# A residual pair of conditioned layers: W and the first two batches loaded as whole rows and turned by TensorE

## The edit

- W is loaded by one DMA in whole rows of 512 floats, behind the two column loads, and x of batches 0 and 1 by one DMA each in whole rows. TensorE turns them: the rows are the weights, 32 columns at a time, the identity moves, and the four 32-column groups write four quarters of the partitions of xt_ps. ScalarE and VectorE read W from there (hi part, square, lo part); VectorE copies x from there.
- Styles and norms have cond_t or style_sq as weights of 32 columns (batches) and 128 columns of affine_t or w_sq moving; VectorE turns the results in 32x32 blocks. The tables are 32 batches wide.
- The 6 unused products with the identity (12 records) ahead of the first decoder products are gone.
- The turn of batch 1 and make_u(6) now come ahead of early tile (1,0); the turns of U go between the passes of early tile (1,2); early tile (1,3) goes to a bank of y_ps, between the product of batch 2 with U and its ranks.
- The late steps begin one batch later; x1 of batch 2 is copied by VectorE; VectorE turns all of batch 3 before the lo parts of batch 2.

```diff
--- before.py
+++ after.py
@@ -32,7 +32,7 @@
     U_BANKS = -(-K // KB)
     EARLY = 2
     LATE = [(e, t) for e in range(EARLY) for t in range(NT)]
-    STACK_STEPS = [EARLY + e * (NT + 1) for e in range(EARLY)]
+    STACK_STEPS = [EARLY + 1 + e * (NT + 1) for e in range(EARLY)]
     TILE_STEPS = [STACK_STEPS[e] + 1 + t for e, t in LATE]
     HALVES = (slice(0, S // 2), slice(S // 2, S))
     END_OPS = 3
@@ -70,12 +70,9 @@
         va_stat = [sb(f"va_stat{n}", [P, C], fp32r) for n in range(EARLY)]
         w_hi = sb("w_hi", [P, CT, C], fp32r)
         w_lo = sb("w_lo", [P, CT, C], fp32r)
-        style_sq = sb("style_sq", [P, CT, B])
-        var = sb("var", [P, CT, B])
-        inv = sb("inv", [P, CT, B])
-        newton = sb("newton", [P, CT, B])
-        d_tab = sb("d_tab", [P, CT, B])
-        s_tab = sb("s_tab", [P, CT, B])
+        style_sq = sb("style_sq", [P, CT, BG])
+        d_tab = sb("d_tab", [P, CT, BG])
+        s_tab = sb("s_tab", [P, CT, BG])
         u_last = sb("u_last", [P, B])
         x_blocks = [sb(f"x_blocks{n}", [P, TB, RUN]) for n in range(2)]
         xt_early = [sb(f"xt_early{n}", [P, CT, S]) for n in range(EARLY)]
@@ -86,10 +83,13 @@
         y = sb("y", [P, NT, S])
         z_blocks = [sb(f"z_blocks{n}", [P, TB, RUN]) for n in range(2)]
 
-        w_blocks = z_blocks[0]
+        w_rows = z_blocks[0][:, :, :].rearrange("p (t n) k -> p t (n k)", t=NT)
+        early_rows = [buf[:, :, :].rearrange("p (t n) k -> p t (n k)", t=NT) for buf in x_blocks]
         v_raw = z_blocks[1][:, 0:4, :].rearrange("p n k -> p (n k)")
         v_perm = z_blocks[1][:, 4:8, :].rearrange("p n k -> p (n k)")
-        w_t, w_sq = x1t[1], x1t[0]
+        turned = [z_blocks[1][:, 8 + n, :] for n in range(2)]
+        var, inv, newton = (z_blocks[1][:, 10 + n, :].rearrange("p (c b) -> p c b", c=CT) for n in range(3))
+        w_sq = x1t[0]
         affine_rows = y[:, 0:MT, :].rearrange("p a (t m) -> p (a t) m", m=MU)
         affine_t = y[:, MT:2 * MT, :]
 
@@ -134,6 +134,7 @@
         affine_turned = sem("affine_turned")
         affine_kept = sem("affine_kept")
         style_done = sem("style_done")
+        style_turned = sem("style_turned")
         s_ready = sem("s_ready")
         s_squared = sem("s_squared")
         w_turned = sem("w_turned")
@@ -141,6 +142,7 @@
         w_lo_done = sem("w_lo_done")
         w_squared = sem("w_squared")
         norm_done = sem("norm_done")
+        norm_turned = sem("norm_turned")
         norm_step = sem("norm_step")
         root_ready = sem("root_ready")
         d_ready = sem("d_ready")
@@ -162,6 +164,7 @@
         early_y_done = sem("early_y_done")
         early_y_kept = sem("early_y_kept")
         early_y_moved = sem("early_y_moved")
+        rows_turned = sem("rows_turned")
         xt_turned = sem("xt_turned")
         xt_copied = sem("xt_copied")
         h_done = sem("h_done")
@@ -195,16 +198,26 @@
 
         x_v = x.rearrange("b (n r) (a k) -> b a r n k", r=Q, a=QUADS)
         out_v = out.rearrange("b (n r) (a k) -> b a r n k", r=Q, a=QUADS)
-        w_v = weight.rearrange("(n r) (a k) -> a r n k", r=Q, a=QUADS)
+        w_v = weight.rearrange("(t p) c -> p t c", p=P)
+        early_v = x.rearrange("b (t p) c -> b p t c", p=P)
         affine_v = affine_w.rearrange("(x p) m -> p x m", p=P)
         dec_v = w_dec.rearrange("(m p) n -> p m n", p=P)
         dec_blocks = dec_v[:, :, 0:C * K].rearrange("p m (a t h n) -> p m a h t n", a=QUADS, t=CT, n=CHUNK)
         bdec_v = b_dec[0:C * K].rearrange("(a t j k) -> a j t k", a=QUADS, t=CT, k=K)
+        def by_row(o_cols):
+            return o_cols.rearrange("p (x t r) -> p x t r", x=QUADS, t=NT)
+
+        def by_tile(o_cols):
+            return o_cols.rearrange("p (t x r) -> p x t r", x=QUADS, t=NT)
+
         quads = [slice(a * Q, (a + 1) * Q) for a in range(QUADS)]
 
         def run_steps(eng, step):
             for b in range(EARLY, B):
                 step(b, last=b == B - 1)
+
+        def early_bank(e, t):
+            return y_ps[1][:, :] if (e, t) == LATE[-1] else xt_ps[:, t, :]
 
         def store_half(eng, b, m, some_quads):
             part = slice(m * TB // 2, (m + 1) * TB // 2)
@@ -234,12 +247,12 @@
 
             eng.dma_start(cond_rows[:, :], cond).then_inc(cond_loaded, 16)
             eng.dma_start(affine_rows, affine_v).then_inc(affine_loaded, 16)
-            load_x(0)
-            eng.wait_ge(weight_loaded, 16 * QUADS)
+            eng.dma_start(early_rows[0], early_v[0]).then_inc(x_loaded[0], 16)
+            eng.wait_ge(weight_loaded, 16)
             for q in range(CHUNKS):
                 load_dec(q)
-                if q == 4:
-                    load_x(1)
+                if q == 3:
+                    eng.dma_start(early_rows[1], early_v[1]).then_inc(x_loaded[1], 16)
 
             eng.wait_ge(dec_loaded[(CHUNKS - 2) % DEC_BUFS][MT - 1], 16 * ((CHUNKS - 2) // DEC_BUFS + 1))
             load_x(EARLY)
@@ -279,12 +292,11 @@
 
         @block.scalar
         def _(eng):
-            for a in range(QUADS):
-                eng.dma_start(w_blocks[quads[a], :, :], w_v[a]).then_inc(weight_loaded, 16)
             eng.dma_start(col_rows[0:CT, :].rearrange("c (a j) -> c a j", a=QUADS),
                           affine_b.rearrange("(a c j) -> c a j", a=QUADS, c=CT)).then_inc(cols_loaded, 16)
             eng.dma_start(col_rows[CT:2 * CT, :].rearrange("c (a j) -> c a j", a=QUADS),
                           bias.rearrange("(a c j) -> c a j", a=QUADS, c=CT)).then_inc(cols_loaded, 16)
+            eng.dma_start(w_rows, w_v).then_inc(weight_loaded, 16)
 
             eng.wait_ge(cond_zeroed, 1)
             eng.wait_ge(small_turned, 1)
@@ -293,9 +305,7 @@
 
             for m in range(MT):
                 eng.wait_ge(affine_turned, m + 1)
-                eng.activation(affine_t[:, m, :].rearrange("m (t a j) -> m a t j", t=CT, a=QUADS),
-                               y_ps[m][:, :].rearrange("m (a t j) -> m a t j", t=CT, a=QUADS),
-                               ACT.Identity).then_inc(affine_kept, 1)
+                eng.activation(affine_t[:, m, :], y_ps[m][:, :], ACT.Identity).then_inc(affine_kept, 1)
             eng.wait_ge(v_zeroed, 1)
             for g in range(4):
                 eng.dma_start(v_raw[g * GR:g * GR + K, :], v_mat).then_inc(v_loaded, 16)
@@ -303,10 +313,11 @@
 
             def keep_w(c):
                 eng.wait_ge(w_turned, c + 1)
-                eng.activation(w_hi[:, c, :], w_t[:, c, :], ACT.Identity).then_inc(w_hi_done, 1)
+                eng.activation(by_tile(w_hi[:, c, :]), by_row(xt_ps[:, c, :]), ACT.Identity).then_inc(w_hi_done, 1)
 
             def square_w(c):
-                eng.activation(w_sq[:, c, :], w_t[:, c, :], ACT.Square).then_inc(w_squared, 1)
+                eng.wait_ge(w_lo_done, c + 1)
+                eng.activation(w_sq[:, c, :], xt_ps[:, c, :], ACT.Square).then_inc(w_squared, 1)
 
             def split_early_x(b, c):
                 eng.wait_ge(xt_turned, CT * b + c + 1)
@@ -325,13 +336,15 @@
                 if e == 1 and t == 0:
                     eng.wait_ge(u_made, 6)
                 eng.wait_ge(early_y_done, NT * e + t + 1)
-                eng.activation(late_y[1][t] if e else y[:, t, :], xt_ps[:, t, :], ACT.Identity,
+                eng.activation(late_y[1][t] if e else y[:, t, :], early_bank(e, t), ACT.Identity,
                                bias=cols[:, CT + t:CT + t + 1], scale=d_tab[:, t, e:e + 1]).then_inc(early_y_kept, 1)
 
             def copy_xt(b, c0):
                 eng.wait_ge(xt_turned, CT * b + c0 + 2)
                 if b == EARLY:
-                    eng.wait_ge(early_y_kept, NT * (EARLY - 1) + c0 + 2)
+                    eng.wait_ge(early_y_kept, NT * EARLY - 2 if c0 == 0 else NT * EARLY - 1)
+                if b == EARLY + 1:
+                    eng.wait_ge(x1_kept, c0 + 2)
                 if b > EARLY:
                     eng.wait_ge(xm_lo_done, CT * (b - 1) + c0 + 2)
                 eng.activation(xt_ps[:, c0:c0 + 2, :], xt[b % 2][:, c0:c0 + 2, :], ACT.Identity).then_inc(xt_copied, 2)
@@ -361,8 +374,14 @@
                 eng.activation(y[:, t, :], y_ps[t % 2][:, :], ACT.Identity, bias=cols[:, CT + t:CT + t + 1],
                                scale=d_tab[:, t, b:b + 1]).then_inc(y_scaled, 1)
 
-            for c in range(CT):
-                keep_w(c)
+            keep_w(0)
+            keep_w(1)
+            square_w(0)
+            keep_w(2)
+            square_w(1)
+            keep_w(3)
+            square_w(2)
+            square_w(3)
             split_early_x(0, 0)
             eng.wait_ge(bdec_zeroed, 1)
             for g in range(4):
@@ -371,8 +390,6 @@
             for c in range(1, CT):
                 split_early_x(0, c)
             keep_rows(0)
-            for c in range(CT):
-                square_w(c)
             keep_rows(1)
             eng.wait_ge(v_ordered, 1)
             eng.activation(v_stat[:, :], v_perm[:, :], ACT.Identity).then_inc(v_hi_done, 1)
```

(129 more changed lines are left out.)

## The computation

```python
# x (16, 512, 512), mu = w = cond (16, 256), W_dec (256, 513 * 30), V (30, 512)
U = (mu @ W_dec + b_dec).reshape(B, 513, 30)
param = einsum('bik,kj->bij', U, V)
x = x + einsum('bsd,bde->bse', x, param[:, :-1]) + param[:, -1][:, None]

styles = w @ (affine_w / 16).T + affine_b                  # (16, 512)
ws = weight[None] * styles[:, None, :]
dcoefs = rsqrt(sum(ws * ws, axis=2) + 1e-8)                # (16, 512)
y = einsum('blc,oc->blo', x * styles[:, None, :], weight) * dcoefs[:, None, :]
x = x + clip(y + bias, -256, 256)
```

## Baseline

| | before |
|---|---|
| median of 3 runs | 289.05 us (288.19 to 292.02) |
| the profiled execution | 290.41 us, its span 288.6 us |
| mean granted TensorE clock | 0.969 |
| TensorE products, busy | 257.4 us (89%) |
| VectorE / ScalarE / GpSimd busy | 175.2 / 190.1 / 119.9 us |
| HBM read, written | 34.44 MB, 16.78 MB |

### One profiled run, no edit

How to read it: one execution, slowest core, us unless ns; L and a number is a source line. 1 busy time by engine, 2 the same in 40 slices (tenths; PEclk the granted TensorE clock), 3 DMA queues, 4 the chain that set the end, 5 groups by cost and what they waited for, 6 DMA issues and landing times.

```text
span 288.6 us, 4543 instructions
## 1 busy us (share of the span) xinstructions
PE 257.4 (89%) x1615; PEld 195.5 (68%) x1615; DVE 175.2 (61%) x323; ACT 190.1 (66%) x303; POOL 119.9 (42%) x134
## 2 busy tenths in 40 slices
PE   0399999796959869999999999999999999999991
PEld 0284855344837648787878777787878787878880
DVE  0265320610675287878786949796969787772443
ACT  0356352470474598979797869978778788797430
POOL 4001000003000525565748473748485757555750
PEclk9999799999977998999999999999999999999997
DMA  7999999999707704857566584699392925073555
GB/s 197 235 336 384 384 312 271 380 316 196 162 11 148 145 1 102 191 122 170 127 168 145 149 167 126 132 251 240 107 210 85 236 56 140 8 187 104 148 148 145
DMA packets 79867, 51.52 MB, mean 179 GB/s; under 512 B 3420, under 2 KB 79724, under 8 KB 79844
## 3 DMA queue, kind: packets, MB, share of 16 engines
q1 hardware_dynamic: 75568, 49.31, 66.2%
q10 hardware_dynamic: 4276, 1.92, 2.6%
HBM read 34.44 MB, written 16.78 MB: 177 GB/s over the span
## 4 chain that ended last, share of the span: by engine, by line
PE 79%; DMA 8%; ACT 6%; DVE 2%; issue 1%; ACTq 1%; SPq 1%; POOLq 0%; POOL 0%
PE y_ps L837 18%; PE y_ps L838 17%; PE y_ps L839 17%; DMA dec<-in_L_cond_W_dec_dram 6%; PE h_ps L785 5%; PE xt_ps L808 4%; PE y_ps L777 4%; DMA col_rows<-in_L_cond_bias_dram 3%; PE xt_ps L837 3%; PE xt_ps L839 2%; PE xt_ps L838 2%; PE r_ps L877 1%; PE r_ps L761 1%; ACT xm_hi L427 1%; ACT h_stack L343 1%
## 5 line engine op out<-in xcount | busy, mean ns | idle before, releaser
L837 PE MATMUL y_ps<-xm_hi,w_hi 128*128 128x512 f32 (+1 forms) x224 | 90.9, 406 | 4.7 <-ACT y L361 3.9
L838 PE MATMUL y_ps<-xm_lo,w_hi 128*128 128x512 f32 (+1 forms) x224 | 89.3, 399 | 0.0
L839 PE MATMUL y_ps<-xm_hi,w_lo 128*128 128x512 f32 (+1 forms) x224 | 89.1, 398 | 0.0
L717 POOL TENSOR_TENSOR y<-y,x1t 128x512 f32<-128x512 f32 x54 | 70.0, 1296 | 8.0
L711 POOL TENSOR_SCALAR y<-y 128x512 f32<-128x512 f32 x54 | 33.2, 615 | 87.6 <-ACT y L361 87.6
L506 DVE SCALAR_TENSOR_TENSOR xm_lo<-xt_ps,s_tab,xm_hi 128x512 fp32r<-128x512 f32 x56 | 40.8, 747 | 43.0 <-ACT xm_hi L427 43.0
L361 ACT ACTIVATE y<-y_ps,cols,d_tab 128x512 f32<-128x512 f32 x55 | 42.7, 780 | 29.4 <-PE y_ps L839 28.9
L837 PEld LDWEIGHTS y_ps<-xm_hi,w_hi 128*128 128x128 f32 x224 | 43.0, 192 | 17.9 <-ACT y L361 5.4
L839 PEld LDWEIGHTS y_ps<-xm_hi,w_lo 128*128 128x128 f32 x224 | 43.0, 192 | 9.5
L838 PEld LDWEIGHTS y_ps<-xm_lo,w_hi 128*128 128x128 f32 x224 | 43.1, 192 | 8.8
L527 DVE STREAM_TRANSPOSE z_blocks<-y 128x512 f32<-128x512 f32 x54 | 36.2, 686 | 7.0 <-POOL y L717 6.9
(11 more groups left out here) (117 smaller groups left out, 247.8 us busy)
## 6 DMA issues: line engine op xcount, KB each, us to landing
x_blocks<-in_x_dram SPq DMA_DIRECT2D x64, 256.0 KB, 4.7
dec<-in_L_cond_W_dec_dram SPq DMA_DIRECT2D x16, 960.0 KB, 12.2
out_dram<-z_blocks SPq DMA_DIRECT2D x52, 256.0 KB, 4.1
z_blocks<-in_L_cond_weight_dram ACTq DMA_DIRECT2D x4, 256.0 KB, 6.4
out_dram<-u_rows SPq DMA_DIRECT2D x4, 256.0 KB, 4.6
out_dram<-xt_early SPq DMA_DIRECT2D x4, 256.0 KB, 4.1
y<-in_L_cond_affine_w_dram SPq DMA_DIRECT2D x1, 512.0 KB, 5.0
out_dram<-z_blocks SPq DMA_DIRECT2D x4, 128.0 KB, 2.7
```

Of the source, the lines that this page charges most:

```text
L717: eng.tensor_tensor(y[:, t, :], y[:, t, :], x1t[b % 2][:, t, :], ALU.add).then_inc(z_ready, 1)
L837: eng.matmul(bank[:, cols], w_hi[:, c, out_cols], xm_hi[b % 2][:, c, cols], start=c == 0, stop=False)
L838: eng.matmul(bank[:, cols], w_hi[:, c, out_cols], xm_lo[b % 2][:, c, cols], start=False, stop=False)
L839: last = eng.matmul(bank[:, cols], w_lo[:, c, out_cols], xm_hi[b % 2][:, c, cols], start=False, stop=c == CT - 1)
```

## A guess before measuring

Bound by TensorE waiting for the decoder matrix until 68.8 us, with no idle TensorE time after 110 us. Terms 3 + 2.3 + 1.5, about 7 us, gave 282 us, range 277.5 to 286.5.

## On the chip

The edit saved 3.7% of the run time.

The change takes 279.44 us (278.34 to 279.81, 4 runs) against 289.81 us for the kernel before on the same chip: ratio 0.9631, 95% interval 0.9557 to 0.9705, some 10.4 us faster. The profiled execution took 279.45 us, its span is 277.7 us, 10.9 less than before.

The account below looks back on a forecast made before the run.

Parts of the forecast that it names:

- the front: Up to the decoder's last chunk: whole rows bring it 4 us sooner, TensorE's extra work eats about 1; 3 us in the sum.
- TensorE keeps up: Ahead of the decoder's last chunk: TensorE loses 10.0 us of products, gains turns, and eats only about 1 of 4 us.
- a filled wait: Behind the last chunk: early tile (1,3), moved between the product with x and the ranks, fills the 2.3 us h_stack wait.
- a warmer clock: Stage at 84.2 to 88.0 us, at granted clock 0.50: partly warmer, worth 1 to 2 us, 1.5 in the sum.
- what is saved ahead of it does reach the end: After 110 us: TensorE has no idle time, so whatever is saved ahead of it reaches the end.
- the length of the runs: Loads of W and x in pieces of 128 floats run at 286 and 255 GB/s; whole rows should raise the rate.
- the 10 us of products that fall away: TensorE loses style products (3.60 us), 12 unused products (2.75) and norm products (3.67); styles and norms return as about 2.
- The estimate for the turns: Turns in 32-column form on TensorE: W, batch 0 and batch 1 cost 4.8 us each, W mostly in idle time.
- x1's copy on VectorE costs nothing: Copies of x1 on VectorE: thought to cost nothing that ends last.

## Review

### Why the prediction was right, and which of its steps failed

The forecast was 282 us, from 277.5 to 286.5, out of three terms: 3 us from the front (whole rows load faster, so the decoder's last chunk is there sooner, and TensorE keeps up), 2.3 us from a filled wait behind it, 1.5 us from a warmer clock. Measured: 279.4 us against 289.8, ratio 0.9631 (0.9557 to 0.9705), 10.4 us. The direction and the range hold; the sum of 7 us was put together wrongly. That it came near is partly luck: the wait and the clock were given 2.6 us too much, and a moved call worth 2.8 us was given nothing.

**The cause of the outcome.** TensorE bounds the kernel, and the change made it stand still for 21.7 us instead of 31.2 and run at a clock of 0.994 instead of 0.969; its work is nearly the same. The largest parts are the front, where the decoder's last products end 3.8 us sooner, and one moved call in the step of batch 2. By the spans of one execution each: 288.6 us before; 285.1 with the new front alone; 281.0 with the front, the ranks of batch 3 moved and VectorE's turns of batch 3 in one piece; 277.7 with all. By the ratios the front alone is worth 1.3% (3.8 us; the interval is 0.7% to 1.9%), and the place of batch 3's ranks 0.95% (2.8 us; as one moved line in the kernel before, 0.9905 with the interval 0.9871 to 0.9938; undone in the change, 0.9730 against 0.9631). The new order of the last early tiles, with one of them behind the product of batch 2 with U, gives about 1.2 us when it alone is undone (0.9672 against 0.9631, intervals that overlap). These add up to 7.8 us of 10.4; the other 2.6 are within the intervals of the ratios and were not assigned. By the spans the tail undone alone costs 1.0 us, but together with the late steps and ScalarE's copy of x1 3.3, where the ratios say 1.3. Behind 120 us TensorE stands still for 6.5 us before and 6.6 after, so what is saved ahead of it does reach the end, as the forecast said.

**The step that was missing: the ranks of batch 3.** The diff moved one call, the products that add batch 3's ranks, from behind output tile (2,2) to ahead of it, and the forecast priced it at nothing. These products release a long row of ScalarE work: copies of x1, four hi parts, a stack for batch 0, and only then y of tile (2,2), whose bank the next main tile needs. In the kernel before that row starts at 99.47 us and y at 105.77; TensorE, done with its tile, waits 2.75 us and then makes eight products at 0.43 us each and not 0.23, at the lower of its two levels (1.2 GHz; the mean granted clock of 105 to 110 us is 0.70). With this line alone moved in the kernel before, the row starts at 96.36 us, the wait is 0.6 us, the clock stays at 1.00, and from the product of batch 3 with U to the end it takes 194.8 us, as in the change, and not 198.9. The trace of before shows this wait (TensorE for ScalarE's y: 3.9 us in 2 waits, the longest 2.7), the largest of all behind the decoder. The forecast did not ask which line of the diff touches it.

**The front: right in size, half right in its reason.** It was forecast at 3 us and measured at 3.8. The decoder's last products end at 64.9 us and not at 68.8. Most of that is one wait: before, TensorE stood for 3.1 us until the last half of the last chunk was there, at 67.75 us; in the change the last chunk is there when TensorE comes to it at 63.24 us. The forecast saw that the DMA engines move 286 and 255 GB/s where x and W are loaded and 385 elsewhere, and put it to the length of the runs (128 floats). That step failed for the most part. With the loads in runs of 128 floats again, but each across all 128 partitions, the kernel lost 0.25% (0.9656 against 0.9631, not clear of the interval), and its last decoder products ended at 64.85 us. Its DMA engines moved 346 GB/s at 5 to 10 us, where the kernel before has 286 and the change 365. While x of batch 1 was loaded they moved 348 GB/s (307 with the slow end of that load), where the kernel before has 195 and the change 403. So the old loads lacked breadth first, since each went to 32 partitions, and length second. That is read from the rates of three kernels and not isolated, since the order of the loads differs from before too (W behind the small column loads, x of batch 1 behind chunk 3 and not 4); no run put that order back.

The Trainium skill has a reason for breadth in "SBUF — State Buffer", section "Door 1: The DMA port swizzle": a transfer's bandwidth depends on how many of the 16 ports its partitions reach, and by the bits that it names 32 consecutive partitions reach 8 of them. The trace agrees: 195 GB/s with loads on 32 partitions at 42.5 to 45 us before, 348 with the same runs on 128 partitions. In the change x of batch 2 is still loaded in four parts of 32 partitions; it takes 10.33 us to land, at 66.2 us, and is now what the chain runs through. Whether whole rows would bring it sooner was not run.

**TensorE keeps up: right, but not for the reason given.** The forecast counted on the 10 us of products that fall away. With the old style and norm products put back into the change (1.89 and 3.68 us where it has 0.44 and 0.87, and a clock of 0.72 behind them) the last decoder products end 0.8 us later and the kernel takes 0.46% more, within the interval. The 2.75 us of unused products were put back in no run. The front had 3.5 us of idle TensorE time at 15 to 20 and 40 to 55 us to take them in. The estimate for the turns, 4.8 us for each of W and the two batches, was near: W took 5.91 us, batch 0 3.79 (1.96 and 1.83). They are that cheap since products on different columns of the array overlap: 32 of this shape (32 weight columns, 128 columns moving) pass in 1.12 us when the first layer's product is made, 35 ns each, though a single one lasts 273 ns; with 128 weight columns four take 0.46 us when U is turned, 115 ns each, at the same full clock. The narrower weight loads have a part in this that no run tells apart. The Trainium skill states the overlap in "TensorE: Matmul & The Clock Gate", section "Part 3: Packing small matmuls — row/col tiling": array tiles at different positions work at the same time, and the trace agrees: 35 ns each, where one lasts 273.

**The filled wait and the clock: right in kind, too large.** These were forecast at 3.8 us together. Both are real: the wait of 2.3 us for the stacked ranks is gone, and the first tiles of batch 2 run at 1.00 where it was 0.50; with the old order both came back (2.3 us; 0.71 and 0.61). But the change pays for it elsewhere. From the last decoder products to the product of batch 2 it takes 8.5 us (64.94 to 73.43); before it was 10.0 with one more tile of some 2.8 us in it, so 7.2 would be fair. The 1.3 us lie for the most part in waits of TensorE ahead of the turns of U (0.7 us for ScalarE, which copies the rows; and before the turns at 69.21 us the loading of their weights stood 0.55 us for VectorE, which first turns batch 2, just landed). Undoing this order of the early tiles alone cost 1.2 us by the ratio (0.9672 against 0.9631, not clear of the interval), where 3.8 were forecast.

**The late steps one batch later: rightly left out.** With them put back alone, the ratio is 0.9632 against 0.9631. That x1's copy on VectorE costs nothing was assumed and not run alone; put back on ScalarE together with the late steps and the tile order, it left the ratio at 0.9676, where the tile order alone has 0.9672.

### What to carry to other kernels

For each line of a diff that moves work, find the largest wait in the profile behind that place and ask whether this work stands ahead of its releaser: here one moved call took away a wait of 2.75 us and the slow clock behind it, 2.8 us beside the 3.8 of the whole new front. Spread a load over all partitions before caring for the length of its runs: with the same runs, loads on 32 partitions went at 195 GB/s here and loads on 128 at 348. And a saving at an engine that has waits in the same stretch is worth only what exceeds them.

### What the runs showed of the hardware that was not expected

- A "busy" share of the DMA engines does not tell what they move: 1.26 with 195 GB/s (loads on 32 partitions, runs of 128 floats), 1.15 with 346 (128 partitions, the same runs), 1.05 with 403 (128 partitions, runs of 512 floats).
- One wait of TensorE of 2.75 us was followed by eight products that take about 0.43 us each and not 0.23 (107.10 to 110.49 us), so it cost some 1.6 us (8 times 0.2) more behind it. In the run with the ranks moved back in the changed kernel, where the wait was 2.1 us, the granted clock stayed at 1.00 (85 to 95 us).
